# The last four chunks of x in a tensor of their own, each piece one contiguous stretch

## What was changed

The host cuts x at chunk 60. The tensor `x` now holds only chunks 0 to 59, so a row of it is 60 x 2 KB = 120 KB in HBM instead of 128 KB. The last four chunks go into a second tensor `xe`, one row of floats, in which each of the pieces of 2, 1 and 1 chunks is stored as a stretch of its own: 128 partitions one behind the other, 512 KB, 256 KB and 256 KB. The loads of these three pieces read from it; issues, order, sizes, semaphores and destinations in SBUF stay as they were. Of the kernel's inputs there is one more.

```diff
 PIECES = [4] * 15 + [2, 1, 1]
+EARLY = sum(chunks for chunks in PIECES if chunks == PIECES[0])
 LOADS = [(sum(PIECES[:n]), chunks) for n, chunks in enumerate(PIECES)]
...
-def program(nc, x, xo, smalls, out):
+def program(nc, x, xe, xo, smalls, out):
...
                 of = slice(first, first + chunks)
-                sp.dma_start(image[:, of], x[:, of]).then_inc(x_in[piece % IN_FLIGHT], 16)
+                late = xe[P * CW * (first - EARLY):P * CW * (first - EARLY + chunks)] if first >= EARLY else None
+                sp.dma_start(image[:, of], x[:, of] if late is None else
+                             late.rearrange("(p c w) -> p c w", p=P, c=chunks)).then_inc(x_in[piece % IN_FLIGHT], 16)
...
-    maps = [{"x": np.ascontiguousarray(placed[b]), "xo": np.ascontiguousarray(onto[b]), "smalls": smalls} for b in range(B)]
+    late = [placed[:, :, first:first + chunks].reshape(B, -1) for first, chunks in LOADS if first >= EARLY]
+    late = np.concatenate(late, axis=1)
+    maps = [{"x": np.ascontiguousarray(placed[b, :, :EARLY]), "xe": np.ascontiguousarray(late[b]), "xo": np.ascontiguousarray(onto[b]), "smalls": smalls} for b in range(B)]
```

## The computation

```python
def _L0_conv_ref(x, w1, b1, w2, b2, cweight):
    P = 4
    h = jnp.einsum('bchw,oc->bohw', x, w1) + b1[None, :, None, None]
    h = jax.nn.gelu(h, approximate=False)
    y = jnp.einsum('bchw,oc->bohw', h, w2) + b2[None, :, None, None]
    b, c, H, W = y.shape
    y = y.reshape(b, c, H // P, P, W // P, P).transpose(0, 2, 4, 3, 5, 1)
    yf = jnp.fft.rfft2(y.astype(jnp.float32), axes=(3, 4), norm='ortho')
    w = cweight[..., 0] + 1j * cweight[..., 1]
    yf = yf * w
    y = jnp.fft.irfft2(yf, s=(P, P), axes=(3, 4), norm='ortho')
    y = y.transpose(0, 5, 1, 3, 2, 4).reshape(b, c, H, W)
    return y.astype(x.dtype)

def _gn(v, G=32, eps=1e-5):     # groups of 2 of the 64 channels, over the whole image
    ...
    return ((g - m) / jnp.sqrt(s + eps)).reshape(v.shape)

# x is (8, 64, 256, 256) float32, HID = 256
x = x + _L0_conv_ref(_gn(x), w1, b1, w2, b2, cweight)
```

## The kernel as it stood

| | before |
|---|---|
| measured, median of 2 | 301.77 us |
| profiled execution | 301.86 us; span of its slowest core (3) 300.1 us |
| spans of cores 0 to 7 | 299.8, 298.6, 299.2, 300.1, 299.0, 299.1, 299.4, 298.8 us |
| mean of the image begins to be written (L443), cores 0 to 7 | 58.91, 57.58, 57.86, 59.16, 58.02, 57.94, 58.46, 57.60 us |
| TensorE busy, core 3 | 252.7 us (84%) |
| VectorE / ScalarE / GpSimd busy | 203.9 / 159.5 / 91.9 us |
| loads image<-x, issue to landing | 15 of 1024 KB: 12.3 us; 1 of 512 KB: 12.0; 2 of 256 KB: 8.5 (medians) |
| DMA packets, whole span | 12696, of which under 512 B 1408, under 2 KB 1664, under 8 KB 10752 |

### Profiler output for the unedited kernel

The page is one execution under the profiler, slowest core; times in us unless marked ns, Lnnn a source line. Parts: engine busy times, 40 slices in busy tenths (PEclk is TensorE's granted clock), DMA queues, the critical chain, the costliest instruction groups (busy, mean ns, idle before and its releaser), DMA issues.

```text
span 300.1 us, 5217 instructions; the slowest of 8 cores (298.6 to 300.1 us)
## 1 busy us (share of the span) xinstructions
PE 252.7 (84%) x2146; PEld 132.6 (44%) x2146; DVE 203.9 (68%) x281; ACT 159.5 (53%) x183; POOL 91.9 (31%) x80
## 2 busy tenths in 40 slices
PE   0200048799999999999999999999999999999992
PEld 0000047765445554555445444444444445565551
DVE  0678887787545564557535577887777888897446
ACT  1200003585568555875565777766666776644630
POOL 0100000064133312332122355566666665410000
PEclk9999999599999999999999999999999999999999
DMA  7999999920000000000000068888888787999507
GB/s 164 309 348 346 343 345 327 301 81 1 2 0 0 2 0 0 2 0 0 3 0 2 0 211 275 273 253 289 272 268 280 250 257 208 283 341 265 217 2 280
DMA packets 12696, 51.01 MB, mean 170 GB/s; under 512 B 1408, under 2 KB 1664, under 8 KB 10752
## 3 DMA queue, kind: packets, MB, share of 16 engines
q1 hardware_dynamic: 12528, 50.58, 52.1%
q10 hardware_dynamic: 144, 0.09, 0.2%
HBM read 33.89 MB, written 16.78 MB: 169 GB/s over the span
## 4 chain that ended last, share of the span: by engine, by line
PE 78%; DMA 18%; DVE 2%; issue 0%; SPq 0%; DVEq 0%
PE slots L620 39%; DMA image<-x 18%; PE slots L594 12%; PE slots L599 10%; PE slots L604 10%; PE slots L641 5%; PE slots L685 2%; DVE image L503 2%; PE slots L655 1%; SPq L266 0%; DVE stats L520 0%; PE slots L674 0%; DVEq L138 0%; DVEq L498 0%
## 5 line engine op out<-in xcount | busy, mean ns | idle before, releaser
L346 ACT ACTIVATE hid<-slots,small 128x1024 f32<-128x1024 f32 x128 | 131.8, 1121 | 64.7 <-PE slots L604 64.7
L620 PE MATMUL slots<-hid,small 128*64 128x512 f32 x512 | 119.0, 600 | 0.0
L461 DVE STREAM_TRANSPOSE image<-slots 128x512 f32<-128x512 f32 x64 | 67.9, 1061 | 70.0 <-PE slots L620 70.0
L335 POOL TENSOR_SCALAR xh<-image,nmean 128x512 fp32r<-128x512 f32 x61 | 60.8, 1002 | 73.2 <-PE slots L604 70.7
L455 DVE SCALAR_TENSOR_TENSOR xl<-image,nmean,xh 128x512 fp32r<-128x512 f32 x64 | 66.9, 1088 | 0.8 <-POOL xh L335 0.7
L620 PEld LDWEIGHTS slots<-hid,small 128*64 128x64 f32 x512 | 33.3, 136 | 67.8 <-issue 46.7
L594 PE MATMUL slots<-xh,w1h 64*128 64x512 f32 x256 | 53.2, 413 | 0.0
L599 PE MATMUL slots<-xh,w1l 64*128 64x512 f32 x256 | 50.1, 388 | 0.0
L604 PE MATMUL slots<-xl,w1h 64*128 64x512 f32 x256 | 50.1, 388 | 0.0
L520 DVE BATCH_NORM_STATS2 stats<-image 128x6 f32<-128x512 f32 x59 | 36.7, 681 | 15.6 <-DMA image<-x 15.6
L685 PE MATMUL slots<-wconv 128*128 128x128 f32 x96 | 18.4, 366 | 31.4 <-DVE stats L520 31.4
(11 more groups left out here) (39 smaller groups left out, 51.7 us busy)
## 6 DMA issues: line engine op xcount, KB each, us to landing
image<-x SPq DMA_DIRECT2D x15, 1024.0 KB, 12.3
sums<-xo SPq DMA_DIRECT2D x24, 512.0 KB, 6.2
out<-sums SPq DMA_DIRECT2D x24, 512.0 KB, 4.6
image<-xo SPq DMA_DIRECT2D x8, 512.0 KB, 9.0
out<-image SPq DMA_DIRECT2D x4, 512.0 KB, 6.7
out<-image SPq DMA_DIRECT2D x8, 256.0 KB, 2.2
image<-x SPq DMA_DIRECT2D x1, 512.0 KB, 12.0
image<-x SPq DMA_DIRECT2D x2, 256.0 KB, 8.5
```

What stands on the lines that cost most here:

```text
L335: nc.gpsimd.tensor_scalar(xh[:, c % RING_X], image[:, c], nmean[:], 1.0, ALU.add, ALU.mult).then_inc(high_ready, 1)
L346: nc.scalar.activation(hid_of(u), h_of(u), ACT.Gelu, bias=b1[:, u % SETS:u % SETS + 1]).then_inc(gelu_done, 1)
L461: V.transpose(turned(c), y_of(c)).then_inc(transposed, 1)
L620: last = T.matmul(y[i * C:(i + 1) * C], w2[:, m], hid_of(u)[:, i], start=m == 0, stop=m == SETS - 1)
```

## Measured

The edit hardly moved the run time (+0.39%).

The changed kernel took 302.71 us (median of 43 executions), the kernel before 301.87 us (42) beside it. A few executions on either side, above 325 us, had one die at a lower clock and are left out of the ratio and of what follows. The ratio of the others is 1.0039, 95% interval 1.0027 to 1.0052: slower, by some 1.2 us. Their means are 303.06 and 301.87 us, their medians 302.51 and 301.84; the mean shows more than the median because of how the executions lie.

The account below looks back on a forecast made before the run. The prediction took the slowest core's loads of x, up to the mean of the image, as the bound, with a fixed some 241 us behind. Half of 0.84 us credited gave 301.8 - 0.4 = 301.4 us, range 300.3 to 302.5.

Parts of the forecast that it names:

- A microsecond saved in the load is a microsecond of the result: Load phase until about 57 us: time saved there on the slowest core shortens the whole kernel by as much.
- behind it nothing is elastic: After the mean of the image: each core has some 241 us left, whenever its mean comes (59.16 or 57.58 us).
- The missing 0.29 MB is 0.84 us, I credit half: Loads at 51 to 54 us: bytes short of 345 GB/s; half blamed on scattered short rows, a gain of 0.4 us.
- I count nothing: Large pieces of x, rows 120 KB apart instead of 128: 345 GB/s looks like a queue limit, so no gain.
- Sixteen queues crowd into one short stretch of HBM: Strongest way to slower: last 1.05 MB loads at 230 instead of 330 GB/s, 1.4 us more, 303.2 us.

## Afterwards

### Why the prediction was wrong

**The main cause.** The change gained nothing where it was to gain, and lost by TensorE's clock. The forecast was 0.4 us less; the kernel became 1.2 us slower (ratio 1.0039; means 303.06 and 301.87 us, where the medians of all executions are 302.71 and 301.87). The last chunk was counted 0.7 us sooner on average over the eight profiled cores, but the mean of the image was not formed sooner (58.12 us against 58.19), since VectorE then waited for ScalarE's share of the statistics. And on one core the lower clock fell on the first real matmuls. In the profiled execution (304.61 us) seven cores end at 298.1 to 299.6 us. Core 5 ends at 302.7 us: its granted clock is 0.52 from 59.5 to 66.5 us, a pair of matmuls takes 0.63 us instead of 0.39, and the first group of them 6.68 us instead of 4.33.

How much of the 1.2 us that makes is an estimate. 16 of 40 executions were at 303.6 us or more (median 304.2, the others 302.3), none of 39 before; 16/40 x 1.9 us is 0.8 us in the mean, about two thirds of the loss. None of the 16 was profiled; that they are of the same kind as the profiled one is inferred from the times of their cores, of which one or a few lie some 2 us above the rest. In 10 of the 16 the slowest core has the mean clock of the profiled one, 0.987 or 0.988. In six it has 0.981 or 0.982, more of a lower clock than any trace from beside the result shows; without these six the estimate is 0.5 us. In a second profile of the changed kernel a core showed the same as core 5 (clock 0.53 from 59.5 to 66.5 us, 243.3 us from mean to end). The price by itself: without the placeholder products behind the last count, the kernel before took 304.13 us against 302.98 beside it, loads untouched, and the cores that had the lower clock at that place alone needed 242.5 to 242.8 us from the mean to the end instead of some 241.

Why there: on core 5 the contiguous pieces land before VectorE wants them, so it is done with its last chunk about 1 us sooner, and waits 1.23 us for ScalarE before the gathering, the pass that merges the statistics of all chunks. The placeholder products, matmuls whose results nobody reads, that keep TensorE busy are released by VectorE's counts; so TensorE idles 0.85 us just ahead of the real work, behind an earlier gap of 2.51 us. The slowest core before had an earlier gap too, of 1.95 us, and the lower clock from 54 us; its placeholder products then ran slowly enough to fill the time (22 of them in one stretch of 4.89 us), and the clock was back when the real matmuls began. Most cores do it so. Of the 32 cores in the profile of the kernel before and three of the changed kernel, 27 fell between 51 and 56 us and were back at 1.00 by 61 us, three never fell, and two fell at 59 us and paid; one of the 27 fell a second time, at 60 us, and paid too.

Which of the two gaps lets the clock fall at 59 us stays open, but the traces narrow it. Over all profiles but those with the gaps filled, nine cores reached the gathering without having left the upper clock, all behind an earlier gap of 1.94 to 2.51 us. Of the three with 0.73 to 0.89 us of idleness just ahead of the gathering two fell; of the six with 0.28 us there or none, none did. That speaks for the second gap, the one that waiting for ScalarE opens. But one core with 0.73 us did not fall, and the one that fell a second time had no such gap.

With 19 more placeholder products in all the gaps the wait for ScalarE stayed, but all 16 cores of two profiles kept a clock of 1.00 up to and into the real matmuls, where three of 24 cores of the changed kernel had the lower one. The median was 303.13 us, against 303.95 for the changed kernel on the same chip. The intervals of the two ratios overlap (1.0007 and 1.0019), and a few executions near 304 us stayed. So that filling helps is shown in the clock, and only likely in the time.

**"A microsecond saved in the load is a microsecond of the result", since "behind it nothing is elastic": failed.** It held on most cores: in the profile of each kernel span less time of mean is 240.9 to 241.3 us on 15 of 16 cores. The 16th, core 5, has 243.4 us. The stretch behind the mean has a second length, set by TensorE's clock at its start. The profile before had the sign of it: on its slowest core the granted clock was 0.50 from 54 us and 0.70 from 59.5 to 61 us, and the real matmuls began at 61.08.

The Trainium skill, TensorE: Matmul & The Clock Gate, section "What's actually happening", says that "activity releases the throttle" and that idling brings it back. The trace agrees as far as it goes: the kernel with the filled gaps never fell there, the one without late placeholders was low on every core. The same page ("Wait — 56ns, not 53.3ns?") gives 426.7 and 215.7 ns from start to start for 512 columns at the two levels; in the chain of waits one pair, its two matmuls on the two halves of the rows, follows the other after 0.43 and 0.23 us, which comes close.

**"The missing 0.29 MB is 0.84 us, I credit half": failed, in its worth.** The prediction read the dip to 266 and 230 GB/s at 51 to 54 us as bytes that contiguous rows would win back, and let the mean follow the last count of VectorE. The rate there rose to 340 and 322 GB/s, and VectorE was through at 56.54 instead of 57.58 us. But the mean came at 59.26 us where it had been 59.16. The prediction took the last piece for the end of the phase. It was one of two ends. The other, ScalarE with chunks 58, 59 and 60, came at most 1.2 us sooner, and on two of eight cores VectorE had waited for it before the change already: from its start on chunk 58 to the gathering pass 4.47 us in the changed kernel (53.31 to 57.78 us). In the changed kernel all eight do, 0.54 to 1.23 us. And that start hangs on the last large piece. On the slowest cores it was there at 53.31 us and not at 52.47, over the eight cores at 52.16 us on average and not at 51.81. The pieces in flight share the queues, so what the small ones won, the large one may have lost; one profile of each kernel doesn't show more. Nor was the missing 0.29 MB all there to win: before, the dip was followed by 363 and 336 GB/s on average over the cores, after by 311 and 271, and from 49 to 57 us a core moved 2.44 MB in both kernels. The gain of 0.4 us was a gain of 0.

**"I count nothing" for the new row pitch of the large pieces: right, as far as the runs can tell.** They run at 343 GB/s with the new pitch and 345 with the old, and with the pitch alone changed the ratio was 1.0002 (0.998 to 1.0025). The Trainium skill, DMA: Bandwidth & Descriptors, section "Latency and other measured facts", tells of lost rate at row pitches that are large powers of two, 2 MiB and more; here 128 KB and 120 KB are far below that, and no difference shows.

**"Sixteen queues crowd into one short stretch of HBM" and the last pieces come at 230 GB/s, 303.2 us: did not happen.** The contiguous pieces landed sooner. The time came near that figure by another way.

**What stays open.** The lower group, median 302.3 us, is still some 0.4 us above the kernel before, and no run isolates that. Nor is it shown in time, only in the order of events, that contiguity rather than pitch is to blame: alone they gave ratios of 1.0003 and 1.0002 on a chip where the kernel before took 303.10 us, 1.3 us more than beside the result, and where the changed kernel itself did not run.

### What to carry to other kernels

Before a transfer is sped up, find who ends second. Here the last pieces stood on the chain, but ScalarE's share of the statistics would have ended the phase at most 1.2 us sooner, and took the whole gain. A low rate in one window is not yet lost time: look at the windows behind it too. Where placeholder products keep TensorE's clock up, they hang on the events that pace them: whatever moves those events moves the clock, and a fall that costs nothing at 53 us cost 2.4 us at 60. When a small change makes a kernel slower by a third of a per cent, look at all executions and all cores first: one core in one execution of two or three may carry the whole difference.

### What was not expected of the hardware

The granted clock also had a third level, and fell to it while TensorE was busy without a break. Core 2 in the second profile of the changed kernel:

```profile
60.00:68.00 8.00, 8.00 (x54) 4.81 (x54) 7.07 (x10) 6.49 (x8) 5.51 (x7) 1.00 0.16 65
68.00:84.00 16.00, 16.00 (x86) 8.16 (x86) 8.74 (x11) 7.21 (x8) 2.92 (x5) 0.82 0.01 2
84.00:100.00 16.00, 16.00 (x102) 8.36 (x100) 8.01 (x10) 11.20 (x12) 4.89 (x6) 1.00 0.00 0
```

The 0.82 is no mixture of 1.00 and 0.50: microsecond by microsecond the granted clock is 0.81 from 69 to 84 us. Core 3 beside it has the same 0.81 over the same time, cores 6 and 7 from 70 to 72 us, and the other four are at 1.00 then. Core 2 needed 243.2 us from mean to end, as much as a core with the lower clock at the start. With the gaps filled, cores 6 and 7 have 0.81 together in two stretches of some 4 us, at 192 and 224 us, and needed 242.2 and 242.3 us from mean to end, some 1.2 us more than the other six; core 7 was the slowest of that profile. What brings this level is not shown. It came to neighbours at once, with TensorE counted as busy all the time, so it is hardly the gaps between placeholder products, and filling these does not remove it. The profiles taken beside the result, of the kernel before and of the changed one, have no such stretch in the main part, and in the 16 executions of 303.6 us or more the neighbour of the slowest core (0 and 1, 2 and 3, and so on) took 301.0 us or less.
